# Attention in a fused language-model layer: the row-maximum transfers are begun by ScalarE instead of SyncE

## What was changed

The wait for the copy of the maxima and the DMA that carries them move from SyncE's program to ScalarE's. There they stand right behind the copy, and the DMA goes by ScalarE's queue. The number of DMAs, their bytes and their semaphores stay as they were, and so do SyncE's twelve part transfers.

```diff
@@ block.sync, step(s), slots i = 0 to 15
-                    if mg := m_group(s, i, 1):
-                        b, g = mg
-                        sp.wait_ge(mrows_ok, b * NM + g + 1)
-                        sp.dma_start(Qs[b % 2][ROWS_B:ROWS_C, g * MG:(g + 1) * MG, :].rearrange("p h (t q) -> p (h t) q", q=P),
-                                     mrows[g % 2][:, :]).then_inc(max_in[g], 16)
@@ block.scalar
+            def maxima_row(b, g):
+                act.wait_ge(mrows_ok, b * NM + g + 1)
+                act.dma_start(Qs[b % 2][ROWS_B:ROWS_C, g * MG:(g + 1) * MG, :].rearrange("p h (t q) -> p (h t) q", q=P),
+                              mrows[g % 2][:, :]).then_inc(max_in[g], 16)
+
@@ block.scalar, step(s)
                     if mg := m_group(s, i, 1):
                         maxima(*mg)
+                        maxima_row(*mg)
```

## The computation

```
h = table_lookup(ids)                      # 8 x 256 tokens, 256 wide, quantised table
x = layernorm(h)
q, k, v = x@Wq.T+bq, x@Wk.T+bk, x@Wv.T+bv  # 16 heads of 16
scores = q@k.T / sqrt(16) + slopes * dist  # per batch and head, 256 x 256
h = h + softmax(scores) @ v @ Wo.T + bo
h = h + moe(layernorm(h))                  # 64 experts, 6 for each token, and a shared one
```

## Where the time went without the edit

| | before |
|---|---|
| median of 3 runs | 848.19 us (844.6 to 851.5) |
| the profiled execution | 843.75 us, span 841.9 us |
| attention stage | about 188 to 440 us |
| busy over the span: PE, DVE, ACT, POOL | 67%, 73%, 50%, 41% |
| busy from 310 to 340 us: PE, DVE, ACT, POOL | 24.20, 26.04, 17.11, 15.86 of 30 us |
| chain that ended last: PE, DVE, DMA, ACT | 44%, 23%, 13%, 7% of the span |
| of it the maxima's DMA | 4% |

### One profiled run, no edit

One profiled execution on the slowest core, in us unless ns is written; L12 is line 12 of the kernel. 1 busy time (PEld: TensorE's weight loads), 2 busy tenths in 40 slices (PEclk: granted clock), 3 DMA queues, 4 the chain that ended last, 5 costly groups with the idle time before them and its releaser, 6 DMA issues.

```text
span 841.9 us, 16030 instructions
## 1 busy us (share of the span) xinstructions
PE 565.6 (67%) x3937; PEld 448.1 (53%) x3937; DVE 617.1 (73%) x1686; ACT 422.3 (50%) x735; POOL 348.6 (41%) x392
## 2 busy tenths in 40 slices
PE   2040000347789797877784179999999999999982
PEld 1030000234556465645442178888888888888872
DVE  6789999526787988975785565666766667676588
ACT  3577775225566555645452104656565555555310
POOL 7860000212221365554444762555555555555400
PEclk9999999968999889989796559999999999999996
DMA  8999995095954627357511225565766565555296
GB/s 320 409 419 425 428 424 214 25 169 84 174 133 51 75 83 116 83 115 95 169 63 59 102 93 165 168 183 166 217 188 182 168 202 153 159 153 162 101 419 247
DMA packets 71885, 154.96 MB, mean 184 GB/s; under 512 B 10590, under 2 KB 53909, under 8 KB 67974
## 3 DMA queue, kind: packets, MB, share of 16 engines
q1 hardware_dynamic: 55846, 114.67, 48.0%
q0 software_dynamic: 13056, 36.55, 12.0%
q10 hardware_dynamic: 2942, 3.25, 1.1%
HBM read 153.63 MB, written 45.56 MB: 237 GB/s over the span
## 4 chain that ended last, share of the span: by engine, by line
PE 44%; DVE 23%; DMA 13%; issue 7%; ACT 7%; POOL 4%; SPq 1%; ACTq 1%; DVEq 0%; POOLq 0%
PE pT L1672 18%; DMA ring<-in_table 8%; PE pF L1680 7%; DVE ring L953 7%; DMA ring<-mrows 4%; PE pS L1662 4%; PE pC L1504 3%; POOL xs L664 3%; PE pF L1538 3%; ACT ring L884 2%; DVE nmax L1115 2%; PE pF L1455 2%; DVE ring L1441 2%; DMA ring<-parts 1%; ACT ring L735 1%
## 5 line engine op out<-in xcount | busy, mean ns | idle before, releaser
L713 POOL DMA_INDIRECT ys<-ring x160 | 153.2, 958 | 136.8 <-DVE ring L1398 70.8
L1672 PE MATMUL pT<-ring 128*128 128x128 f32 x1280 | 174.0, 279 | 16.3 <-ACT ring L884 11.5
L1672 PEld LDWEIGHTS pT<-ring 128*128 128x128 f32 x1280 | 155.4, 191 | 28.5 <-ACT ring L884 19.3
L884 ACT ACTIVATE ring<-ring 128x768 f32 x160 | 133.8, 837 | 19.4 <-PE pF L1680 15.4
L1115 DVE TENSOR_REDUCE nmax<-pS 128x2 f32<-128x512 f32 x128 | 87.6, 689 | 66.7 <-PE pS L1476 64.8
L664 POOL DMA_INDIRECT xs<-x,slot_u x96 | 93.2, 971 | 84.4 <-DVE slot_u L1281 57.0
L735 ACT ACTIVATE ring<-ring 128x3072 f32<-128x3072 f32 (+3 forms) x36 | 89.6, 2501 | 40.5 <-DMA ring<-in_table 40.4
L953 DVE TENSOR_TENSOR ring<-ring 128x3072 f32<-128x3072 f32 (+3 forms) x32 | 98.7, 3085 | 10.8 <-ACT ring L735 10.0
L1405 DVE TENSOR_TENSOR ring<-ring,pT 128x128 f32<-128x128 f32 x160 | 45.6, 285 | 76.3 <-ACT ring L869 75.4
L1680 PE MATMUL pF<-ring 128*128 128x256 f32 x320 | 95.7, 381 | 0.3 <-DVE ring L1405 0.3
L869 ACT ACTIVATE ring<-pT 128x128 f32<-128x128 f32 x160 | 44.0, 275 | 98.9 <-PE pT L1672 98.9
(11 more groups left out here) (256 smaller groups left out, 1007.4 us busy)
## 6 DMA issues: line engine op xcount, KB each, us to landing
ring<-in_experts SPq DMA_DIRECT2D x160, 384.0 KB
ring<-in_table SPq DMA_DIRECT2D x30, 1536.0 KB, 15.8
ring<-xs SPq DMA_DIRECT2D x160, 137.0 KB
ring<-parts SPq DMA_DIRECT2D x96, 128.0 KB
ring<-ys SPq DMA_DIRECT2D x8, 1536.0 KB, 17.1
xs<-padrow SPq DMA_DIRECT2D x4, 2192.0 KB, 10.3
ys<-ring POOLq DMA_INDIRECT x160
ring<-in_table SPq DMA_DIRECT2D x3, 768.0 KB, 12.2
```

The lines of the kernel that those rows point to most:

```text
L713: pool.indirect_dma_start(ys, bass.IndirectOffsetOnAxis(row_u[:, j:j + 1], 0), y_t[j], None)\
L884: act.activation(stage[j % NSTAGE], w_ring[:, bass.ds(slot, WROW)], ACT.Copy).then_inc(staged_ok, 1)
L1672: ins = pe.matmul(pT[j % 2][:, w * P:(w + 1) * P], stage[j % NSTAGE][:, c * 2 * P + w * P:c * 2 * P + (w + 1) * P], xT_t[j % 2][:, c * P:( ...
```

## Measured

Change in run time: +3.0%.

The changed kernel takes 870.79 us (median of four runs, 868.57 to 871.23) against 846.98 us for the kernel before (four runs, 844.6 to 851.5). The ratio is 1.0296 with a 95% interval of 1.0251 to 1.0342, so it is slower by about 25 us (the two medians are 23.8 us apart). The forecast was 845 us. Single executions of one kernel are scattered by up to 2%, a few by more; ratios leave out those that stand high, medians take in all, and lines are read only from profiled executions that do not stand high.

A forecast was written before the change was run, and what follows sets the result against it. The prediction took TensorE's 16.5 us of waits for the maxima's transfers in the attention stage to bound the gain. 10 us saved less 7 us of ScalarE's time gave a 3 us gain: 845 us, range 835 to 856 us.

The forecast's parts named there:

- What bounds the stage: Attention stage: each batch stands once on the second maxima group's transfer; TensorE's 16.5 us of waits on these transfers bound the gain.
- The saving of 1.5 us a batch, 10 us in all: Second group's maxima transfer, out of the queue with eight parts ahead: 1.5 us saved in six or seven batches, some 10 us.
- In the last batch, where no parts are sent, it still took 4.53 us: Last attention batch: the maxima transfer still takes 4.53 us without parts, so the change does not take the transfer away.
- What the change adds: ScalarE beginning the maxima transfers: 717 ns each, 23 us over 32, mostly in ScalarE's idle time or where VectorE leads.
- ScalarE's price, 23 us on the engine and 7 us on the path: Attention stage: 32 transfers at 717 ns; on the chain about 0.8 us a batch, 6 us, plus perhaps 1 us elsewhere.
- The strongest way to the other side, 860 us: Own queue no quicker, DMA engines loaded with parts; ScalarE pays 717 ns on two or three groups a batch: about 860 us.
- The strongest way to more, 835 us: Attention stage: the maxima transfer falls to 3 us in every batch, giving about 835 us.

## Afterwards

### Why the prediction was wrong

The main cause of the measured 25 us is one that the prediction did not count: SyncE's waits for the copies of the maxima had also held back what stood behind them in SyncE's program. With the waits gone SyncE begins all twelve part transfers of a batch, and the padding, without stopping for the maxima, which then meet them on the DMA engines. With SyncE's waits alone put back, and the maxima's transfers left with ScalarE, the kernel took 852.84 us, a ratio of 1.0052 (1.0008 to 1.0095) where the change had 1.0296. That is 21 of the 25 us. A wait for the second group's copy before the last four parts alone brought back about 14 us, one for the last copy of the batch before the padding alone about 8 us; each of these is uncertain by some 6 us.

Point by point:

- **What bounds the stage**, the transfer of each batch's second group of maxima, was right in the main. The chain stands on it in six of eight batches before and in seven after. TensorE's waits for the maxima rose from 16.5 to 30.8 us. That is half of the stage's 29 us. Another 9.9 us is TensorE being busy longer with the same matmuls, at a mean granted clock of 0.88 instead of 0.90; the prediction had no term for it, and how much of it is due to the clock stays open.
- **The saving of 1.5 us a batch, 10 us in all**, is the first step that failed. The prediction held that a transfer outside the queue of the parts would go faster. The transfers became 2 us longer instead, 6.77 against 4.73 us over six batches. When the parts were held back until the maxima had landed, they took 1.71 to 1.75 us on the same ScalarE queue. So the length goes with what else the DMA engines have to carry, and the own queue does not get round it.
- **"In the last batch, where no parts are sent, it still took 4.53 us"** was read as the length of the second group's transfer when nothing hinders it. It is neither. The row, at 414.25 us, is the first group of that batch, and it was hindered: the padding's 2.2 MB had been begun at 407.00 us and landed 11.0 us later, and the DMA share was 0.65 while the maxima travelled. The second group of that batch began at 424.22 us, with the DMA engines idle (share 0.01), and TensorE went on 1.75 us later, on SyncE's own queue. So the trace before already held both lengths, with load and without. This misreading limited the hoped-for gain but hid the mechanism.
- **What the change adds** was put down as ScalarE's time alone, and what SyncE does when it no longer waits was put at nothing. This is the second step that failed. The part transfers keep their number, bytes and semaphores, but not their time: the removed wait had kept the last four behind the second group's maxima. The same goes for the padding. It now began 0.13 us ahead of the second group in one batch, with the twelve parts ahead as well; the transfer took 6.31 us and TensorE waited 3.84 us, where in the kernel before TensorE had not waited for that group at all. With a wait before the padding alone, these were 3.43 and 0.97 us.
- **ScalarE's price, 23 us on the engine and 7 us on the path**: the first was nearly right, 32 times 664 ns is 21 us. The second was rather high. With 32 such transfers begun by ScalarE in addition, in the kernel before, the ratio was 1.0032 (0.9984 to 1.0081), about 3 us; 7 us is the upper end.
- **The strongest way to the other side, 860 us**, named the right place, DMA engines loaded with the parts, but priced it as a gain that does not come plus ScalarE's time. It was a loss: longer waits in nearly every batch, and new ones for third groups (transfers of 6.15 and 6.85 us on the chain). So both this rival and the range, which ended at 856 us, fell short of 870.79 us.
- **The strongest way to more, 835 us**, does not come out of its own terms. If the transfers on the chain, 32.9 us in seven places, all fell to 3 us, 12 us would be saved; less ScalarE's 7 us that gives about 843 us.

The Trainium skill, page "DMA: Bandwidth & Descriptors", section "Issuing engines are not separate DMA queues", says that DMAs of the scalar, sync and gpsimd engines end up on the same 16 DMA engines and interleave, and that starting them from several engines saves only the time to initiate them. The runs agree: single transfers took 5.7 us on SyncE's queue and 7.1 us on ScalarE's, both at a DMA share above 1.1, and 1.7 us on either where the engines were idle.

The same page, section "Queues, rings and completion order", adds that the engines take turns between queues, and that the write which raises the semaphore lands only after every earlier write of that engine, across its queues. That would make a small transfer wait for large ones of another queue at its end, too. No run here separates turn taking from this.

### What to carry to other kernels

A wait in front of a DMA also holds back all that its engine begins later. Before moving it away, list what then starts earlier and whether a small urgent transfer meets it on the DMA engines. To speed up such a transfer, keep bulk transfers out of the time in which it travels, rather than give it a queue of its own; and before calling a row the bare length of a transfer, look which transfer it is and what the DMA share in its window was.

### What the runs showed of the hardware

- A transfer of 2 KB from eight partitions to one lasted 1.71 to 1.75 us with idle DMA engines, whether SyncE or ScalarE began it. Begun by ScalarE with SyncE's part transfers in flight, it lasted 6.1 to 7.8 us on the chain, a factor of about four.
- Beginning the same 2 KB took ScalarE 664 ns towards one partition of SBUF and 270 ns towards a DRAM tensor. Other instructions of ScalarE waited behind it: the engine was idle for 0.80 us before V's copy at 308.64 us in the kernel after. In this kernel that was nearly free, about 3 us for 32 of them.
- TensorE's granted clock stood at 0.50 from 278 to 280 us, behind a wait of 4.42 us that had ended at 276.14 us, and at 1.00 from 280 us on.
